# Splitting the routed experts' weights: from per-expert bursts with two loads each to one third of an expert per routed tile, on two engines

**Trace summary.** How to read it: one execution, slowest core, us unless ns; L and a number is a source line. 1 busy time by engine, 2 the same in 40 slices (tenths; PEclk the granted TensorE clock), 3 DMA queues, 4 the chain that set the end, 5 groups by cost and what they waited for, 6 DMA issues and landing times.

```text
span 696.7 us, 11226 instructions
## 1 busy us (share of the span) xinstructions
PE 596.3 (86%) x3226; PEld 531.9 (76%) x3227; DVE 253.3 (36%) x615; ACT 198.5 (28%) x431; POOL 247.9 (36%) x217
## 2 busy tenths in 40 slices
PE   2677999999999999999969599696899596958993
PEld 2465898889888989889859498585799585848993
DVE  2444464345544444587722122121222121211231
ACT  2615431345134422111113133121223121212321
POOL 5861021001100001400174536556436556474331
PEclk9578999999999999899999799798999897987997
DMA  5955000100020004840348545675345675463352
GB/s 200 351 192 197 16 1 31 61 0 0 30 90 0 0 4 151 279 134 11 135 118 301 143 84 159 189 190 160 91 91 159 189 190 156 99 171 60 76 92 32
DMA packets 26197, 80.70 MB, mean 116 GB/s; under 512 B 3184, under 2 KB 3440, under 8 KB 26160
## 3 DMA queue, kind: packets, MB, share of 16 engines
q0 software_dynamic: 13232, 42.90, 24.3%
q1 hardware_dynamic: 12928, 37.40, 15.3%
HBM read 61.68 MB, written 18.61 MB: 115 GB/s over the span
## 4 chain that ended last, share of the span: by engine, by line
PE 39%; DMA 28%; issue 11%; POOL 9%; DVE 5%; POOLq 4%; ACT 1%; SPq 0%; ACTq 0%; DVEq 0%
PE bank L1028 25%; DMA out<-ysb,row_idx 18%; PE bank L1060 10%; DMA ring_h<-wall 5%; POOL ring_l L464 3%; DMA raw<-wall 2%; PE bank L1035 2%; POOL ring_l L425 2%; POOL out L498 2%; PE bank L1050 1%; DMA acc<-x 1%; POOL xs L474 1%; POOLq L512 1%; POOLq L503 1%; DMA xs<-xn_dram,row_idx 1%
## 5 line engine op out<-in xcount | busy, mean ns | idle before, releaser
L1028 PE MATMUL bank<-ring_h,xT_h 128*128 x304 | 105.3, 347 | 18.1 <-POOL ring_l L464 10.3
L498 POOL DMA_INDIRECT out<-ysb,row_idx x37 | 59.4, 1606 | 115.7 <-ACT ysb L674 73.6
L1028 PE MATMUL bank<-ring_l,xT_h 128*128 x304 | 100.1, 329 | 0.0
L1028 PE MATMUL bank<-ring_h,xT_l 128*128 x304 | 99.9, 329 | 0.0
L1060 PE MATMUL bank<-ring_h,gT_h 128*128 (+3 forms) x207 | 90.4, 437 | 5.2 <-DVE gT_l L724 4.4
L722 DVE TENSOR_TENSOR gT_l<-bank,gT_h 128x256 fp32r<-128x256 f32 x69 | 29.2, 423 | 180.0 <-ACT gT_h L567 180.0
L464 POOL TENSOR_TENSOR ring_l<-raw,ring_h 128x1424 f32 (+3 forms) x24 | 79.3, 3318 | 42.7 <-DMA raw<-wall 28.4
L1028 PE MATMUL bank<-ring_h,xTs_h 128*128 128x352 f32 (+2 forms) x272 | 91.0, 334 | 0.0
L1028 PE MATMUL bank<-ring_l,xTs_h 128*128 128x352 f32 (+2 forms) x272 | 88.1, 324 | 0.0
L1028 PE MATMUL bank<-ring_h,xTs_l 128*128 128x352 f32 (+2 forms) x272 | 88.0, 324 | 0.0
L1060 PE MATMUL bank<-ring_l,gT_h 128*128 (+3 forms) x207 | 85.1, 411 | 0.0
(11 more groups left out here) (182 smaller groups left out, 940.6 us busy)
## 6 DMA issues: line engine op xcount, KB each, us to landing
ring_h<-wall POOLq DMA_DIRECT2D x16, 712.0 KB, 6.6
raw<-wall SPq DMA_DIRECT2D x16, 712.0 KB, 4.9
ring_h<-wall POOLq DMA_DIRECT2D x8, 768.0 KB, 7.0
raw<-wall SPq DMA_DIRECT2D x8, 768.0 KB, 8.3
raw<-wall SPq DMA_DIRECT2D x8, 548.0 KB, 3.5
ring_h<-wall POOLq DMA_DIRECT2D x8, 548.0 KB, 4.9
acc<-x SPq DMA_DIRECT2D x4, 1024.0 KB, 6.3
xn_dram<-rows SPq DMA_DIRECT2D x16, 256.0 KB, 2.0
```

Of the source, the lines that this page charges most:

```text
L498: pool.indirect_dma_start(out, bass.IndirectOffsetOnAxis(row_idx[:, t:t + 1], 0), ysb[:, t % 2, :], None, compute_op=ALU.add).then_inc(s_a ...
L1028: o = t_.matmul(out, s, m, start=(n == 0), stop=(n == 3 * len(pairs) - 1))
```

**Timings so far.**

| | before |
|---|---|
| median of 3 runs | 700.55 us (698.05 to 700.74) |
| profiled execution | 698.31 us, span 696.7 us |
| PE (TensorE) busy | 596.3 us, 86% |
| DVE (VectorE) busy | 253.3 us, 36% |
| ACT (ScalarE) busy | 198.5 us, 28% |
| POOL (GpSimd) busy | 247.9 us, 36% |
| `ring_l` subtracts, L464 | 24, 79.3 us on POOL |
| adds to the output, L498 | 37, 59.4 us on POOL |
| hi loads by GpSimd's queue | 32 issues, median 4.9 to 7.0 us to landing |
| raw loads by SyncE's queue | 32 issues, median 3.5 to 8.3 us to landing |

**Computes.**

```python
logits = jnp.einsum('td,ed->te', X, gate_w)
scores = jax.nn.sigmoid(logits)
_, idx = jax.lax.top_k(scores + router_bias[None, :], 2)
w = jnp.take_along_axis(scores, idx, axis=1)
w = w / jnp.clip(jnp.sum(w, axis=-1, keepdims=True), 1e-12)
gate_full = jnp.zeros((T, E)).at[jnp.arange(T)[:, None], idx].set(w)
h1 = jnp.einsum('td,edh->eth', X, W1)
h3 = jnp.einsum('td,edh->eth', X, W3)
y = jnp.einsum('eth,ehd->etd', jax.nn.silu(h1) * h3, W2)
out = jnp.einsum('etd,te->td', y, gate_full) + shared
```

**Change tried.** GpSimd's loads of hi for experts 1 to 7 go. SyncE loads each expert's raw weights in one DMA into one of two buffers (the second overlays the first part of `acc`, which is free once the batches in it are stored). The weights of an expert, 4392 columns with 8 of padding, are cut in three equal pieces of 1464 columns. Each routed tile does one job: ScalarE copies a piece of the raw weights to `ring_h` (`job_hi`), then GpSimd subtracts to give `ring_l` (`job_lo`). The three first tiles of an expert split the next expert, and every further tile does the last piece again; each expert gets at least three tiles, which raises the possible number of tiles, and with it the columns of the routing tables, from 40 to 54. Experts 1 and 2 are no longer split ahead of the routed tiles. VectorE computes the tables of jobs. On TensorE the turning of the tile after next moves from behind `up(1)` to ahead of it, so ScalarE waits for `up(1)` before it overwrites `xT_h`.

```diff
-PIECES = [(0, W13 // 2), (W13 // 2, W13 // 2), (W13, W2C)]
+WC = W13 + W2C + 8
+PIECES = 3
+PW = WC // PIECES
-RT = (2 * TT * P + E * (P - 1)) // P
+MIN_TILES = 3
+RT = 52
+RC = RT + 2
...
+            def load_raw(e):
+                sp.dma_start(raw2[:, e % 2 * WC:(e % 2 + 1) * WC], wall[:, (e + 2) * WC:(e + 3) * WC]).then_inc(s_raw, 16)
...
+            for e in range(3, E):
+                jobs = sp.value_load(first_i[0:1, e - 2:e - 1], min_val=MIN_TILES + 1, max_val=RT)
+                wait_alone(sp, s_job, jobs)
+                sp.wait_ge(s_raw, 16 * (e - 1))
+                load_raw(e)
...
-            pool.wait_ge(s_y, TT)
-            load_hi(1, 0, range(3))
...
-            for n in range(3):
-                split_piece(1, 0, n)
-            pool.wait_ge(s_y, Y0)
-            split_weights(2, WC)
...
+            def job_lo(t):
+                dst = pool.value_load(tile_tab[0:1, JOB_DST, t:t + 1], min_val=0, max_val=RING * WC - PW)
+                src = pool.value_load(tile_tab[0:1, JOB_SRC, t:t + 1], min_val=0, max_val=2 * WC - PW)
+                pool.wait_ge(s_jhi, t + 1)
+                gp.tensor_tensor(ring_l[:, bass.ds(dst, PW)], raw2[:, bass.ds(src, PW)], f(ring_h[:, bass.ds(dst, PW)]),
+                                 ALU.subtract).then_inc(s_job, 1)
+
+            def tile_work(t):
+                job_lo(t)
+                add_tile(t)
...
-                if t < RT - 1:
-                    next_lo(t, 2, (2,))
-                if t < RT - 2:
-                    next_lo(t, 1, (0, 1))
...
-                if t < RT - 3:
-                    next_hi(t)
...
+            def job_hi(t):
+                dst = act.value_load(tile_tab[0:1, JOB_DST, bass.ds(t, 1)], min_val=0, max_val=RING * WC - PW)
+                src = act.value_load(tile_tab[0:1, JOB_SRC, bass.ds(t, 1)], min_val=0, max_val=2 * WC - PW)
+                landed = act.value_load(tile_tab[0:1, JOB_RAW, bass.ds(t, 1)], min_val=16, max_val=16 * (E - 1))
+                wait_alone(act, s_raw, landed)
+                wait_alone(act, s_job, t + 1)
+                a.activation(ring_h[:, bass.ds(dst, PW)], raw2[:, bass.ds(src, PW)], ACT.Copy).then_inc(s_jhi, 1)
+
             def routed(t, k, nxt, turn):
 
                 if nxt:
                     hidden_silu(t + (2 * TT + 1))
                 gT_hi(t + 2 * TT)
+                job_hi(t)
                 if turn:
+                    wait_alone(act, s_h3, t + (2 * TT + 2))
                     xT_hi(t + 2)
...
                     pe.wait_ge(s_xT_l, t + 2)
                     pe.wait_ge(s_silu, t + (2 * TT + 2))
-                    pe.wait_ge(s_wlo, w)
+                    pe.wait_ge(s_job, jobs)
                     up(0, r, xh, xl)
                 turn_g(t + 2 * TT)
+                if turn:
+                    turn_x((k + 2) % 4, landed)
                 if nxt:
                     up(1, r, xh, xl)
-                if turn:
-                    turn_x((k + 2) % 4, landed)
                 r0 = pe.value_load(tile_tab[0:1, IN_RING, bass.ds(t, 1)], min_val=0, max_val=(RING - 1) * WC)
+                jobs = pe.value_load(tile_tab[0:1, DOWN_JOBS, bass.ds(t, 1)], min_val=1, max_val=RC)
+                pe.wait_ge(s_job, jobs)
                 pe.wait_ge(s_ycp, t + 1)
                 down(t + 2 * TT, r0, k % 2, True, True).then_inc(s_y, 1)
```

More of the change, by code:

```diff
@@ L18 @@
 W13, W2C = KC * UP, len(FCH) * D
-WC = W13 + W2C
-PIECES = [(0, W13 // 2), (W13 // 2, W13 // 2), (W13, W2C)]
+WC = W13 + W2C + 8
+PIECES = 3
+PW = WC // PIECES
 PARTS = 8
 PART = 2 * WC // PARTS
-RAW = 3 * W2C
 RING = 3
-RT = (2 * TT * P + E * (P - 1)) // P
+MIN_TILES = 3
+RT = 52
+RC = RT + 2
+assert RT >= 2 * TT + MIN_TILES * (E - 2) and RT % 4 == 0 and W13 <= 2 * PW
 LT = 2 * TT // 4 * 4
@@ L81, in sb @@
             return t
+        raw_at = place["at"]
+        raw = sb("raw", [P, WC], F32)
+        raw2 = sb("raw2", [P, 2 * WC], F32, at=raw_at)
         acc = sb("acc", [P, TT * D], F32)
+        assert place["at"] - 4 * TT * D == raw_at + 4 * WC and WC <= 3 * TB * D
         ident = sb("ident", [P, P], F32)
@@ L103, in flamingo_kernel @@
         iota_e = sb("iota_e", [P, E], F32)
-        iota_t = sb("iota_t", [P, RT + 1], F32)
+        iota_t = sb("iota_t", [P, RC], F32)
         iota_k = sb("iota_k", [P, TT], F32)
@@ L116, in flamingo_kernel @@
         gT_l = sb("gT_l", [P, 3, P], F32R)
-        raw_at = place["at"]
-        raw = sb("raw", [P, RAW], F32)
         ring_h_last = place["at"] + 4 * (RING - 1) * WC
@@ L137, in flamingo_kernel @@
         assert place["at"] <= ring_l_last + 4 * WC
-        place["at"] = raw_at + 4 * 2 * PART
+        place["at"] = raw_at + (4 * 2 * PART + 31) // 32 * 32
         att = sb("att", [P, 2, L], F32)
@@ L142, in flamingo_kernel @@
         wqk_l = sb("wqk_l", [P, CC, 2 * DQ], F32R)
-        assert place["at"] <= raw_at + 4 * RAW
+        assert place["at"] <= raw_at + 4 * WC
         place["at"] = arena
@@ L161, in flamingo_kernel @@
         row_hot = sb("row_hot", [P, TT, P], F32R)
-        tile_hot = sb("tile_hot", [P, TT, 3, RT + 1], F32R)
-        assert place["at"] <= after_ysb
-        place["at"] = after_ysb
+        tile_hot = sb("tile_hot", [P, TT, 3, RC], F32R)
+        place["at"] = max(place["at"], after_ysb)
+        scores_at = place["at"]
         score = sb("score", [P, TT, E], F32)
@@ L173, in flamingo_kernel @@
         tmp = sb("tmp", [P, TT, E], F32)
+        counts_at = place["at"]
         cnt = sb("cnt", [P, TT, E], F32)
@@ L189, in flamingo_kernel @@
         wk_l = sb("wk_l", [P, 2, TT], F32)
[L190 to L196, removed]
+        empty = sb("empty", [P, RC], F32)
+        row_idx = sb("row_idx", [P, RC], U32)
+        row_w = sb("row_w", [P, RC], F32)
+        passed = sb("passed", [P, RC, E - 1], F32)
+        stepped = sb("stepped", [P, RC, E - 1], F32, at=scores_at)
+        assert RC * (E - 1) <= 3 * TT * E
+        before_up = sb("before_up", [P, E - 1], F32)
+        tile_f = sb("tile_f", [P, 5, RC], F32, at=counts_at)
+        assert 5 * RC <= 3 * TT * E
+        tile_i = sb("tile_i", [P, RC], I32)
+        tile_tab = sb("tile_tab", [P, 6, RC], I32)
+        IN_RING, UP_JOBS, DOWN_JOBS, JOB_DST, JOB_SRC, JOB_RAW = range(6)
         used = sb("used", [P, 1], I32)
-        load_tab = sb("load_tab", [P, 3, RT + 2], I32)
-        LOAD, INTO, FOLLOWING = range(3)
+        first_i = sb("first_i", [P, E], I32)
         assert place["at"] <= 229376, place["at"]
@@ L230, in flamingo_kernel @@
         s_wlo, s_shared = sem("s_wlo"), sem("s_shared")
+        s_raw, s_jhi, s_job = sem("s_raw"), sem("s_jhi"), sem("s_job")
         s_xs = [sem(f"s_xs{k}") for k in range(4)]
@@ L316, in _ @@
                 sp.wait_ge(s_xn_st[k], 16 + 16 * TT // 2)
-            def load_raw(e, n):
-                lo, w = PIECES[n]
-                sp.dma_start(raw[:, n * W2C:n * W2C + w], wall[:, bass.ds(e * WC + (2 * WC + lo), w)]).then_inc(s_wraw[n], 16)
-            for n in range(3):
[L324 to L327, removed]
-            store_x2(B - 2, TT - TB + 1)
-            store_x2(B - 1, YACC)
[L330 to L342, removed]
-            sp.wait_ge(s_route, 1)
-            with sp.Fori(2, RT - 2) as t:
-                raw_following(t)
+            def load_raw(e):
+                sp.dma_start(raw2[:, e % 2 * WC:(e % 2 + 1) * WC], wall[:, (e + 2) * WC:(e + 3) * WC]).then_inc(s_raw, 16)
+            for n in range(PIECES):
+                sp.dma_start(raw[:, n * PW:(n + 1) * PW], wall[:, 2 * WC + n * PW:2 * WC + (n + 1) * PW]).then_inc(s_wraw[n], 16)
+            store_x2(B - 2, TT - TB + 1)
+            sp.wait_ge(s_out, 16 * (B - 1))
+            load_raw(1)
+            sp.wait_ge(s_wlo, PIECES)
+            sp.wait_ge(s_raw, 16)
+            load_raw(2)
+            store_x2(B - 1, YACC)
+            sp.wait_ge(s_route, 1)
+            for e in range(3, E):
[3 more added lines that the diff above has]
+                load_raw(e)
             n_used = sp.value_load(used[0:1, :], min_val=LT, max_val=RT)
@@ L362, in _ @@
             gp.iota(iota_e[:, :], pattern=[[1, E]], base=0, **imprecise)
-            gp.iota(iota_t[:, :], pattern=[[1, RT + 1]], base=0, **imprecise)
+            gp.iota(iota_t[:, :], pattern=[[1, RC]], base=0, **imprecise)
             gp.iota(iota_k[:, :], pattern=[[P, TT]], base=0, **imprecise)
@@ L445, in _ @@
                 rstd_2(b, 2)
[L448 to L464, removed]
+            for n in range(PIECES):
+                at = 2 * WC + n * PW
+                pool.dma_start(ring_h[:, at:at + PW], wall[:, at:at + PW]).then_inc(s_whi[n], 16)
+            for n in range(PIECES):
+                at = 2 * WC + n * PW
+                pool.wait_ge(s_wraw[n], 16)
+                pool.wait_ge(s_whi[n], 16)
+                gp.tensor_tensor(ring_l[:, at:at + PW], raw[:, n * PW:(n + 1) * PW], f(ring_h[:, at:at + PW]),
                                  ALU.subtract).then_inc(s_wlo, 1)
-            split_weights(0, 2 * WC)
```

(99 more changed lines are left out.)

**Forecast.** The prediction took TensorE's 6.75 us per routed tile as the bound, with GpSimd's round just inside it. 700.5 - 78 (stalls removed) + 11 (7 near misses, 4 tables) = 633 us; predicted 632 us, 616 to 654 in 8 cases of 10.

**Effect.** The kernel now needs 1.5% more time.

The changed kernel takes 710.6 us (710.13 to 711.67) against 700.6 us before; over all runs that is 1.0149 of the time before, 95% interval 1.0117 to 1.0181. The forecast was 632 us.

A forecast was written before the change was run, and what follows sets the result against it.

The forecast's parts named there:

- GpSimd's hi loads and bursts: Routed tiles: TensorE runs out of gathered rows while GpSimd brings in an expert, about 12 us each; five give back 60 us.
- ScalarE's job fits into slack: Between turned g and turned x: copy about 1.4 us, slack a few tenths; near misses 0.2 us per tile, 7 us.
- 37 tiles: Routed loop: the number of tiles over which the near misses and the slower case were summed.
- the slower case: GpSimd's round grows to about 9 us per tile, 83 us over TensorE's pace, kernel about 709 us; slower had chance 0.05.
- GpSimd's round of 9 us: Add, gather and subtract with register loads and the wait for ScalarE; about 6.5 us was expected, 9 us would end slower.
- one raw load of 2.2 MB per expert: Raw weight loads of the changed kernel: the prediction's sum has no term for them.
- the start gives back 18 us: Where experts 1 and 2 are split: 10 us from a 34 us stretch, plus about 8 us for a stall just ahead.
- VectorE's wider tables cost 4 us: Ahead of the first routed tile: VectorE's wider tables add 4 us.

**Why the prediction was wrong.**

The main cause of the slowdown is a hole of about 1 us in every routed tile. ScalarE's new job, two of its three register reads (with the waits behind them 1.58 us) and its copy of 1.43 us, sits between the copy of the turned g and the copy of the turned x, and TensorE's next product waits for that x. The round went from 6.72 to 7.70 us. Moving nothing but the register reads to the start of ScalarE's round took the kernel from 710.6 to 679.4 us, faster than the 700.6 us before. So the same bytes, copies and subtracts are a gain or a loss by where those reads stand. In the changed kernel, the stalls other than this hole fell from 60.5 to 17.7 us between the first and the last add, 43 us less; the hole took 38 us of that back in 39 rounds, and three added tiles took 20 us more.

1. **That GpSimd's hi loads and bursts cost about 12 us per expert, and go: right.** The chunk of four tiles around such an expert took 39 us before, against 27 us for four tiles without one; in the changed kernel four adds there lie 9.95 + 6.42 + 9.32 + 7.70 = 33.4 us apart, against 30.8 us for four of its plain rounds. Of 12 us some 2.6 are left.
2. **That ScalarE's job fits into slack, with 0.2 us per tile for near misses: this step failed.** The copy was sized well (1.4 us forecast, 1.43 measured); the register reads ahead of it were left out of the sum, as if they ran under other work. One of three does: ScalarE begins them only as the g copies start, each takes some 0.6 us, and the copies are over after the first. Along the loop, the chain of waits goes up(0) 2.2, silu 0.4, g copies 0.5, reads and waits 1.6, job 1.3, x copy 0.6, VectorE's x remainder 0.7 and 0.35 us to the next up(0): 7.7 us, one round, against TensorE's 6.72 us of work. So the round is 0.98 us longer than TensorE's work, where 0.2 us had been counted: 38 us in 39 rounds instead of 7. The run with the reads moved took 31.2 us less. The Trainium skill ("Perfetto Trace Analysis", section "Sequencer Loop") says that control instructions are executed by the engine's sequencer itself, while engine instructions go to a queue. The trace agrees as far as one read runs under the g copies and the two behind it hold up the copy that needs them; the price of a read, 0.28 + 0.15 us and the gaps around it, is from the trace alone.
3. **That 37 tiles run: wrong, 40 do.** The change sets a floor of three tiles per expert, and the forecast counted the 37 tiles of before; two experts have one and two tiles. In the kernel before, raising the floor alone cost 16.3 us (701.0 to 717.3). In the changed kernel the price was not measured by itself; at 16.3 us, or three rounds of 7.7, it is more than the 10 us by which the change is slower.
4. **That the slower case would come from GpSimd's round of 9 us: its time of 709 us was met by luck.** The round was 7.7 us, not 9, and 40 tiles ran, not 37. GpSimd does wait for ScalarE, 1.3 us in each round, but doesn't set the round: with the reads moved, it does the same subtract, add and gather within 6.8 us per tile, as the forecast had said of it.
5. **That one raw load of 2.2 MB per expert has no price, as the forecast gave it none: wrong.** A gather issued 2 us behind a load of 2.2 MB took 7.8 us to land, where the median is 4.2 us:

   ```profile
   420.67 1.60 POOL out L481
   ...
   422.57 7.83 DMA xs<-xn_dram,row_idx
   ```

   With the reads moved and that load cut in three, the kernel took 666.6 instead of 679.4 us. The Trainium skill ("DMA: Bandwidth & Descriptors", section "Issuing engines are not separate DMA queues") says that transfers of all issuing engines run on the same 16 DMA engines and interleave; the trace agrees, the load being SyncE's and the gather GpSimd's.
6. **That the start gives back 18 us: one stall was counted twice. That VectorE's wider tables cost 4 us: right.** From the first routed product to the first add the kernel before took 32.1 us (352.7 to 384.9 us), the changed one 22.7 (359.5 to 382.2 us): 9.5 us gained, not 18. The forecast took 10 us from the stretch of 384 to 418 us, and 8 us more for a stall just ahead of it. But TensorE stops for over 1 us only twice between its first routed product and 418 us in the kernel before:

   ```profile
   363.82 0.42 PE L1028 MATMUL bank<-ring_h,xT_h 128*128 x1 [4.11 <-issue]
   ...
   391.56 1.11 PE L1185 MATMUL bank<-ident,xs 128*128 128x128 f32 x4 [8.29 <-DMA xs<-xn_dram,row_idx]
   ```

   The stall of 8.29 us, for gathered rows, lies with 7.6 us in the stretch of which the 10 us had been reckoned. The other is not of its kind and stays in the changed kernel, with the granted clock at 0.51, the lower of the two levels, behind it:

   ```profile
   370.05 0.66 PE L1013 MATMUL bank<-ring_h,xT_h 128*128 x1 [3.54 <-issue]
   ```

   ```profile
   366.00:370.00 4.00, 0.51 (x3) 0.06 (x1) 1.18 (x2) 0.00 (x0) 0.00 (x0) 0.88 0.41 160
   370.00:376.00 6.00, 5.95 (x23) 5.87 (x24) 0.62 (x2) 1.01 (x3) 0.00 (x0) 0.51 0.20 71
   ```

   Twelve matmuls of `up` take 3.88 us there against 1.95 us at full clock. In the kernel before, the clock is 0.72 in the mean from 363.8 to 370 us, behind the same stall. What holds TensorE there is open in both. The first routed product comes 6.8 us later than before, but 2.7 us of that stand ahead of the tables already: the last batch's stores of rows begin at 262.9 instead of 260.2 us. All six kernels traced here begin them between 260.2 and 263.4 us, whatever was changed. In the run with the job behind the x copy they begin at 260.3 us, and its first routed product, at 356.8 us, comes 4.1 us later than in the kernel before.

The parts close the gap of 79 us between forecast and result: 31 us for the reads (measured), 13 us for the whole raw loads (measured), some 20 us for three tiles (16.3 measured in the kernel before, 3 x 6.72 by the round) and 8.5 us not gained at the start, together 73 us. The rest is in rounds that are still longer than TensorE's work: with the reads moved and the loads cut in three, the adds span 275.1 us, 13 us more than 39 rounds of 6.72, and the forecast had counted 7. The parts come from different kernels and can overlap by a few us.

**What to carry to other kernels.**

When a small job is put on an engine with idle time, walk the loop it is put into, not the engine's busy share: ScalarE was busy for 36% of the span, and a job of 3 us per round still set the round, as it stood ahead of the copy that the next product waits for. Count the register reads and waits that come with a job as part of it, and issue them where the engine waits anyway. And a floor on a data-dependent count is work: look how many of the groups lie under it.

**What had not been expected.**

A register read on ScalarE costs more than a small copy: 0.28 + 0.15 us of its sequencer and gaps, some 0.6 us in all, against 0.28 us for the copy of 96x128. Put behind the x copy, the same job made the changed kernel 41 us slower still (751.2 us, one run), though TensorE's work did not change: GpSimd's add and gather came so late that TensorE waited 40.3 us for gathered rows, instead of 8.3 us.
